# Halving the paired products of a Winograd convolution before, instead of after, the low half of image B on VectorE

## The edit

In the body of a step on VectorE, the `halve` of the paired products (of A and B) is issued after the rest unit's `add_x` and before `low` of image B, instead of right behind that `low`. Nothing else changes: the same instructions with the same operands and semaphores.

```diff
                         if behind:
                             add_x(k - 1, SINGLE, *before)
+                        halve(k, PAIRED, j)
                         if ahead:
                             low(k + 1, B, *following)
-                        halve(k, PAIRED, j)
                         halve(k, SINGLE, j)
```

## The program it belongs to

```python
def _gn(v, G=32, eps=1e-5):
    g = v.reshape(B_, G, C_ // G, H_, W_)
    m = jnp.mean(g, axis=(2, 3, 4), keepdims=True)
    s = jnp.var(g, axis=(2, 3, 4), keepdims=True)
    return ((g - m) / jnp.sqrt(s + eps)).reshape(v.shape)
...
x = x + _L0_conv_ref(_gn(x), L0_conv_weight, L0_conv_bias)   # 3x3, padding 1, stride 1
```

## Where the time went without the edit

| | before |
|---|---|
| median of 3 runs, us | 1498.19 (1497.8 to 1503.15) |
| profiled execution's own time, us | 1496.06 |
| its span, us | 1494.3 |
| TensorE (PE) matmul busy | 1402.4 us (94%) |
| VectorE (DVE) busy | 1347.6 us (90%) |
| ScalarE (ACT) busy | 912.7 us (61%) |
| share of PE in the chain that ended last | 73% |
| mean granted TensorE clock | 0.999 |

### Profiler output for the unedited kernel

The page is one execution under the profiler, slowest core; times in us unless marked ns, Lnnn a source line. Parts: engine busy times, 40 slices in busy tenths (PEclk is TensorE's granted clock), DMA queues, the critical chain, the costliest instruction groups (busy, mean ns, idle before and its releaser), DMA issues.

```text
span 1494.3 us, 49748 instructions
## 1 busy us (share of the span) xinstructions
PE 1402.4 (94%) x21676; PEld 1155.8 (77%) x21676; DVE 1347.6 (90%) x2420; ACT 912.7 (61%) x1538; POOL 78.7 (5%) x133
## 2 busy tenths in 40 slices
PE   1499999999999999999999999999999999999997
PEld 0377878879787877878778787877878878787887
DVE  7989989999998988989999998988989999998995
ACT  6266573856648476673847658476674946657442
POOL 1010010101001010010101001010000101001000
PEclk9999999999999999999999999999999999999999
DMA  6454748557374654838557474745838456474533
GB/s 185 123 149 120 221 110 235 132 166 199 94 226 132 192 146 125 231 96 241 137 168 187 101 225 125 209 132 131 233 85 255 129 170 178 117 216 119 132 100 99
DMA packets 85084, 237.99 MB, mean 159 GB/s; under 512 B 14720, under 2 KB 14848, under 8 KB 78720
## 3 DMA queue, kind: packets, MB, share of 16 engines
q1 hardware_dynamic: 84864, 234.79, 56.2%
HBM read 79.17 MB, written 77.07 MB: 105 GB/s over the span
## 4 chain that ended last, share of the span: by engine, by line
PE 73%; ACT 10%; DVE 7%; DMA 4%; issue 3%; SPq 1%; POOL 0%; ACTq 0%; DVEq 0%; POOLq 0%
PE ps L371 50%; PE ps L388 23%; ACT unread L466 3%; DMA xt<-x 2%; ACT unread L450 2%; ACT va L519 2%; DMA out<-xt 2%; ACT prod L531 1%; DVE diff L671 1%; DVE va L706 1%; ACT split_spread L502 1%; DVE vr L706 1%; DVE v L695 1%; DVE xt L746 1%; ACT vr L519 1%
## 5 line engine op out<-in xcount | busy, mean ns | idle before, releaser
L371 PE MATMUL ps<-va,ua 128*64 128x454 f16 (+2 forms) x6930 | 660.8, 334 | 46.4 <-DVE va L706 15.8
L371 PEld LDWEIGHTS ps<-va,ua 128*64 128x64 f16 x6930 | 429.9, 110 | 182.6 <-issue 22.0
L388 PE MATMUL ps<-va,ua 128*64 128x227 f16 (+1 forms) x6912 | 366.0, 249 | 1.1 <-ACT prod_r L536 1.1
L531 ACT ACTIVATE prod<-ps,unscale 128x336 f32<-128x336 f32 (+1 forms) x384 | 219.4, 580 | 188.9 <-PE ps L371 186.5
L388 PEld LDWEIGHTS ps<-va,ua 128*64 128x64 f16 x6912 | 319.8, 110 | 19.0 <-ACT prod_r L536 1.8
L706 DVE SCALAR_TENSOR_TENSOR va<-v,rstd,va 128x1008 f16<-128x1008 f32 (+1 forms) x128 | 184.6, 1442 | 92.9 <-ACT va L519 92.9
L371 PE MATMUL ps<-st,ur 128*64 128x454 f16 (+2 forms) x2310 | 265.7, 332 | 0.0
L519 ACT ACTIVATE va<-v,rstd 128x1008 f16<-128x1008 f32 (+1 forms) x128 | 163.1, 1274 | 92.0 <-DVE v L699 90.1
L536 ACT ACTIVATE prod_r<-ps,unscale 128x448 f32<-128x448 f32 (+1 forms) x192 | 112.2, 584 | 170.2 <-PE ps L388 169.8
L671 DVE TENSOR_TENSOR diff<-xt 128x896 f32<-128x896 f32 (+1 forms) x192 | 185.8, 968 | 0.3
L371 PEld LDWEIGHTS ps<-st,ur 128*64 128x64 f16 x2310 | 147.7, 109 | 48.8
(11 more groups left out here) (88 smaller groups left out, 1256.6 us busy)
## 6 DMA issues: line engine op xcount, KB each, us to landing
xt<-x SPq DMA_DIRECT2D x32, 1232.0 KB, 9.0
st<-vr SPq DMA_DIRECT2D x192, 171.1 KB, 3.4
out<-xt SPq DMA_DIRECT2D x64, 448.0 KB, 5.0
st<-vr SPq DMA_DIRECT2D x192, 128.4 KB, 3.4
out<-xt SPq DMA_DIRECT2D x64, 336.0 KB, 4.4
xt<-x SPq DMA_DIRECT2D x32, 616.0 KB, 12.4
out<-xt SPq DMA_DIRECT2D x64, 224.0 KB, 2.9
st<-vr SPq DMA_DIRECT2D x64, 171.0 KB, 3.8
```

The lines of the kernel that those rows point to most:

```text
L371: mm = nc.tensor.matmul(to(side), lhs[:, side * REST:(side + 1) * REST], rows_, start=(start and i == 0), stop=(i == TERMS - 1), skip_grou ...
L388: mm = nc.tensor.matmul(ps[i * REST:(i + 1) * REST, R_BANK + chain, 0:n * WP - 1], lhs[:, P:CH], rows_, start=(stage == 0 and i_term == 0) ...
L531: nc.scalar.mul(prod[:, stage, slot, 0:2 * n * W].rearrange("p (t c) -> p t c", c=W), ps[:, slot, 0:2 * n * WP].rearrange("p (t c) -> p t ...
```

## A guess before measuring

The prediction took TensorE to bound the kernel, with some 30 us idle to win; 44 waits x 0.15 us, put at about 6 us less, gave 1492 us, range 1484 to 1499 us.

## Timing with the edit

Faster: a run takes 1.5% less time than it did.

The kernel after takes 1476.32 us, the median of four runs (1474.97 to 1478.59), beside 1498.44 us before (the median of four runs, 1497.80 to 1503.15): a ratio of 0.9847, with a 95% interval of 0.9823 to 0.9871, or about 22 us faster. Its profiled execution took 1474.97 us with a span of 1473.2 us (before: 1494.3).

The account below looks back on a forecast made before the run.

Parts of the forecast that it names:

- TensorE bounds the kernel: Between 100 and 1480 us TensorE is busy 1349.92 of 1380 us, so reordering VectorE can win back some 30 us there.
- the halve never waits for its products: On VectorE, the moved paired halve reads what ScalarE copied one product before the high half, so it fills idle time.
- low of B has some microseconds to spare at TensorE's next step: Low of B, about 0.6 us later where 0.42 us are free, is needed only some microseconds later, so delay costs nothing.
- The 27 waits: Places where TensorE's matmuls waited, 15.0 us in all, for nothing that the profile shows; some were counted as shrinking.
- earlier work on VectorE shortens ScalarE's wait for the rest unit's transform: ScalarE waited 77.8 us in 31 places for it; earlier, it reaches its copies sooner and TensorE's short waits shrink.
- 44 waits: TensorE's 17 waits for ScalarE copies and 27 uncharged ones, estimated to shrink 0.15 us on the mean, about 6 us.
- most of the gain is slack that TensorE never sees: VectorE gains 1.08 us where 1.76 us are free, 0.42 us at another step; TensorE gains only about 6 us.
- The named danger: At steps with little idle time, later low of B delays TensorE 0.6 us in half of 64 steps: 19 us, about 1517 us.

## Looking back

### Why the prediction was wrong

The change makes the kernel 22 us faster, chiefly because it shortens two waits of TensorE that come once in every pair of images, each at the end of a chain that VectorE sets. The first is the wait at the start of a pair for low of B (the low half of image B's planes), 8.4 us in all. The second is the wait for a ScalarE copy ahead of the last stage of products (stage 2) in a pair's third step, of which 11.5 us go. The forecast was about 6 us, 1492 us, with a range of 1484 to 1499.

- **That TensorE bounds the kernel, and that only its idle time can be won: right.** Its idle time fell from 30.1 to 12.6 us in the middle stretch of the run, and its lateness, added up from the starts of its groups of matmuls, by 21.1 us, as much as the span.
- **That the halve never waits for its products: wrong, but without cost.** It waits about 1.1 us in 15 third steps of a pair, since VectorE gets there earlier; low of B still waits behind it for its high half.
- **That low of B has some microseconds to spare at TensorE's next step, so that only ScalarE's copies matter: this is the step that failed.** In the kernel before the spare time is 5.0 and 5.2 us ahead of the second and the fourth step of a pair, but none ahead of the third and the first: there TensorE starts 0.21 us behind low of B's end, every time. The 27 waits that the profile charged to "issue" all lie at these starts, 15 at the first step and 12 at the third, and were waits for this low; the prediction gave them no cause. With the halve moved in the third step of a pair alone, it fills idle time of VectorE there, so that the next low of B, which the first step of the next pair needs, comes earlier. TensorE's wait at that start, 0.56 us in each of 15 pairs, goes to zero, and the kernel is 0.85% faster (0.70% to 1.00%), some 12.7 us. Between its trace and that of before lie 10.6 us of lateness: 8.4 us from this wait, and 2.2 us from an earlier sum of the next image (below). The 12.7 us are from the timed runs.
- **That earlier work on VectorE shortens ScalarE's wait for the rest unit's transform, and so TensorE's waits for copies: right in kind, mis-sized.** The forecast took 0.15 us for each of 44 waits, a figure that it worked out from no row (44 x 0.15 is 6.6 us, which it put at about 6). But ScalarE's path from this transform to the copy ahead of stage 2 in the third step has no idle time (13.93 us before and after), so every tenth of a microsecond that VectorE gives is TensorE's: the wait there fell from 14.9 to 3.4 us, 0.76 us in each of 15 pairs. With the halve moved in the second step alone the kernel was 0.47% faster (0.30% to 0.63%), 7 us: the 11.4 us won at that stage, less about 4 us because low of B came 0.27 us later.
- **That most of the gain is slack that TensorE never sees: right for two of the four steps, among them one with the most idle time to fill.** Moved in the first step alone, where low of B waited 1.76 us, the halve gave nothing (ratio 0.9999, 0.9987 to 1.0011): VectorE then waits 15.4 us longer between 100 and 1480 us for the rest unit's high half, which ScalarE makes behind its sum of the next image, and that sum does not come earlier.
- **The named danger, that a later low of B holds back TensorE: real, and too large by half.** It was priced at 0.6 us, from the halve of a four-tile step (1.08 us) and the idle time of a three-tile step (0.42 us). The three-tile step's own halve takes 0.85 us and overlaps its neighbours, and low of B is 0.27 us later in the second and fourth steps. Moved in the fourth step alone, the halve raises TensorE's wait at a pair's start from 0.56 to 0.83 us, and the kernel does not get faster (ratio 1.0009, 0.9998 to 1.0019). In the whole change the third step's gain of about 1 us covers it: with that step alone moved, 0.56 us of wait go and TensorE starts 0.64 us behind low of B's end instead of 0.21 us.

With the halve moved in the second and third step alone the kernel took 1474.58 us, a ratio of 0.9843 (0.9816 to 0.9870), as much as by the whole change: these two moves make the gain. In the traces of before and after the two waits give 8.4 + 11.5 us, and the later low of B takes about 4 us of it, so some 16 of the 21 us are theirs. The other 5 us or so go with a term that the prediction does not have: ScalarE's sum of the next image, behind whose end comes the low of B for the third step, starts 0.34 us earlier in each of 15 pairs, against TensorE's start of the second step. That start differs from run to run, so it is open how much of it the change brings about. It may also be why the two moves together give a little more than the product of their ratios (0.9868); the interval leaves that open too.

The Trainium skill, Perfetto Trace Analysis, "Optimization Strategy", advises to find the gaps on the contended engine and to identify the semaphore that ends each. Followed through the kernel's list of waits, that advice leads from the gaps called "issue" to low of B. The trace agrees: 0.21 us lie between its end and TensorE's start, at every first and third step of a pair in the kernel before.

### What to carry to other kernels

Before an instruction is moved on an engine that feeds the bottleneck, take each place where the bottleneck waits, also those that the profile gives no name, and look which instruction ended just before (here 0.21 us): that tells which step's delay costs and which step's gain counts. Idle time filled on the feeding engine is worth what the next wait behind it leaves: 1.08 us of it a pair gave nothing where the next wait was for ScalarE's sum of the next image, and 0.42 us a pair gave about as much, 7 us over 15 pairs, ahead of a chain without a pause. Where a loop body has steps of unlike limits, make the change in one step at a time: here that showed which two of the four steps give the 22 us.

### What the runs showed of the hardware that had not been expected

A tiny instruction on GpSimd became up to twenty times longer where VectorE no longer paused. In the kernel before, the last of the four instructions by which GpSimd splits the means runs in the idle time ahead of low of B (between 728.98 and 729.40 us) and takes 0.20 us:

```profile
727.83 1.15 DVE L746 SCALAR_TENSOR_TENSOR xt<-part,biases,xt 128x896 f32<-128x896 f32 x1
...
729.10 0.20 POOL L624 TENSOR_TENSOR pieces<-remain,pieces 128x4 bf16<-128x4 f32 x1
...
729.40 1.62 DVE L706 SCALAR_TENSOR_TENSOR va<-v,rstd,va 128x1344 f16<-128x1344 f32 x1 [0.42 <-ACT va L519]
```

With the halve moved in the second step alone it starts behind low of B's start (730.08 us) and takes 3.97 us, 2.58 us past low of B's end (731.69 us), through a stretch in which VectorE never stands idle:

```profile
730.30 3.97 POOL L624 TENSOR_TENSOR pieces<-remain,pieces 128x4 bf16<-128x4 f32 x1
```

GpSimd's busy time rises with it, from 70.2 us to 138.4 us in the middle of the run, and in all four kernels that move the second step's halve it is above 130 us, in none of the others. It costs nothing here: TensorE's lateness behind the matmuls that read this result is 4.7 us before and after. The Trainium skill, SBUF — State Buffer, "Who interferes with whom", states that a VectorE instruction with two SBUF inputs contends with a GpSimd instruction that reads SBUF. The trace agrees in part: low of B and the instructions that follow it have two such inputs, and the GpSimd instruction took 0.20 us in the gap and 3.97 us beside them. But in one pair, with all steps but the first moved, it took 0.23 us beside VectorE instructions with two such inputs and no pause between them:

```profile
1070.60 0.68 DVE L695 SCALAR_TENSOR_TENSOR v<-diff 128x224 f32<-128x224 f32 x2
1070.81 0.23 POOL L624 TENSOR_TENSOR pieces<-remain,pieces 128x4 bf16<-128x4 f32 x1
```

So the missing pause alone does not decide it, and the cause was not tested.
